# A field-interaction tower: the second half of the batch worked off in two quarters

### Which function is being tuned?

```python
e = jnp.stack([tbl_f[ids[:, f]] for f in range(32)], axis=1)      # 1024 x 32 x 64
rows, cols = np.triu_indices(32, k=1)                             # 496 pairs of fields
pij = jnp.einsum('bpe,dpe,bpd->bp', e[:, rows], kernel, e[:, cols])
z = pij @ W.T + b                                                 # 1024 x 256
h = jnp.concatenate([z, dense_ctx], axis=1)                       # 1024 x 272
h = jnp.maximum(h @ W_top1 + b_top1, 0.0)
h = jnp.maximum(h @ W_top2 + b_top2, 0.0)
y = h @ W_top3                                                    # 1024 x 1
```

### What was edited?

The list of pieces, first column and width, has four entries of 256 columns in place of two of 256 and one of 512. All else follows from that list: a step in the second half then has two units, a batch of sums four groups, a take four pairs, and the stream of matrices is loaded four times and not three.

```diff
-PIECES = ((0, 256), (256, 256), (512, 512))
+PIECES = ((0, 256), (256, 256), (512, 256), (768, 256))
```

### Where does the old version spend its time?

One profiled execution on the slowest core, in us unless ns is written; L12 is line 12 of the kernel. 1 busy time (PEld: TensorE's weight loads), 2 busy tenths in 40 slices (PEclk: granted clock), 3 DMA queues, 4 the chain that ended last, 5 costly groups with the idle time before them and its releaser, 6 DMA issues.

```text
span 466.2 us, 7691 instructions
## 1 busy us (share of the span) xinstructions
PE 431.8 (93%) x3296; PEld 222.8 (48%) x3296; DVE 302.7 (65%) x284; ACT 33.9 (7%) x53; POOL 241.9 (52%) x260
## 2 busy tenths in 40 slices
PE   0878997799999999999989999999999999989996
PEld 0545665467667677676533333333333333324442
DVE  0046767288878787888658788878798787860000
ACT  1120000000010000000100000000100000000222
POOL 5777777777447777777777777777400000000000
PEclk9999999799999999999989999999999999989999
DMA  7433344245434444445313232322211100000000
GB/s 258 122 70 101 101 110 120 49 111 127 119 91 119 118 118 118 116 120 125 90 48 96 69 75 71 74 71 74 63 45 47 45 1 0 1 0 0 1 0 0
DMA packets 24051, 35.94 MB, mean 77 GB/s; under 512 B 6321, under 2 KB 7089, under 8 KB 24018
## 3 DMA queue, kind: packets, MB, share of 16 engines
q1 hardware_dynamic: 15826, 27.05, 19.9%
q0 software_dynamic: 8192, 8.40, 9.4%
HBM read 35.43 MB, written 0.00 MB: 76 GB/s over the span
## 4 chain that ended last, share of the span: by engine, by line
PE 79%; POOL 12%; issue 5%; DMA 2%; DVE 2%; ACT 1%; ACTq 0%; DVEq 0%
PE banks L550 44%; PE row_sums L514 23%; POOL gathered L335 12%; PE banks L570 5%; PE banks L578 3%; PE banks L493 3%; DMA gathered<-in_tbl,ids_sb 2%; PE row_sums L570 1%; DVE products L431 1%; DVE products L437 1%; DMA ids_sb<-in_ids 0%; DVE products L439 0%; ACT fields L374 0%; ACT fields L385 0%; PE banks L585 0%
## 5 line engine op out<-in xcount | busy, mean ns | idle before, releaser
L335 POOL DMA_INDIRECT gathered<-in_tbl,ids_sb x256 | 241.7, 944 | 90.5 <-issue 74.7
L550 PE MATMUL banks<-fields,kernels 64*128 64x256 f32 (+1 forms) x1536 | 243.4, 460 | 1.9 <-DVE products L431 1.1
L550 PEld LDWEIGHTS banks<-fields,kernels 64*128 64x128 f32 x1536 | 140.7, 187 | 103.1 <-DVE products L425 41.8
L431 DVE TENSOR_TENSOR products<-banks,fields 128x1024 f32<-128x1024 f32 x116 | 134.6, 1216 | 52.7 <-PE banks L550 52.7
L425 DVE TENSOR_TENSOR products<-banks,fields 128x1024 f32<-128x1024 f32 (+1 forms) x128 | 144.3, 1184 | 33.5 <-PE banks L550 33.4
L514 PE MATMUL row_sums<-products,selector 128*32 128x256 f32 (+1 forms) x1488 | 122.5, 462 | 2.1 <-DVE products L439 2.1
L514 PEld LDWEIGHTS row_sums<-products,selector 128*32 128x32 f32 x1488 | 42.4, 111 | 67.5 <-issue 33.2
L493 PE MATMUL banks<-identity_sb,gathered 128*128 128x128 f32 x128 | 20.2, 287 | 25.8 <-DMA gathered<-in_tbl,ids_sb 24.7
L350 ACT ACTIVATE fields<-banks 128x1024 f32<-128x1024 f32 (+1 forms) x25 | 17.7, 717 | 252.0 <-PE banks L493 252.0
L493 PEld LDWEIGHTS banks<-identity_sb,gathered 128*128 128x128 f32 x128 | 13.8, 142 | 37.4 <-issue 14.6
L570 PE MATMUL banks<-sums,w_head 128*128 128x512 f32 x48 | 22.3, 614 | 0.0
(11 more groups left out here) (19 smaller groups left out, 23.1 us busy)
## 6 DMA issues: line engine op xcount, KB each, us to landing
kernels<-in_kernel_stream SPq DMA_DIRECT2D x96, 256.0 KB, 2.7
gathered<-in_tbl,ids_sb POOLq DMA_INDIRECT x256
fields<-in_w_top SPq DMA_DIRECT2D x1, 512.0 KB, 3.7
fields<-in_w_rows SPq DMA_DIRECT2D x1, 512.0 KB, 4.6
w_top_sb<-in_w_top SPq DMA_DIRECT2D x1, 512.0 KB
ids_sb<-in_ids SPq DMA_DIRECT2D x1, 128.0 KB, 2.2
identity_sb<-in_identity SPq DMA_DIRECT2D x1, 64.0 KB, 4.3
sums<-in_dense_t SPq DMA_DIRECT2D x4, 16.0 KB
```

The costliest lines, as they stand in the source:

```text
L335: nc.gpsimd.indirect_dma_start(gathered[:, slot, t, EMB * odd:EMB * (odd + 1)], None, tables[field], bass.IndirectOffsetOnAxis(ap=ids_sb[: ...
L431: nc.vector.tensor_tensor(made.rearrange("p (u c) w -> p u c w", c=2), inner[:, :, :, :], second.to_broadcast([P, 2, 2, width]), ALU.mult) ...
L550: last = matmul(bank_pair(FILL_OF_STEP[k])[:, chunk, width * i:width * (i + 1)], kernels[rows, load % KERNEL_SLOTS, at:at + P], fields[row ...
```

### How long did it take before?

| what | before |
|---|---|
| time, median of 3 runs | 469.27 us (467.57 to 469.39) |
| the profiled execution's own time | 468.04 us |
| its span in the trace | 466.2 us |
| TensorE (PE) busy | 431.8 us, 93% |
| VectorE (DVE) busy | 302.7 us, 65% |
| GpSimd (POOL) busy | 241.9 us, 52% |
| ScalarE (ACT) busy | 33.9 us, 7% |
| chain that ended last, largest shares | PE 79%, POOL 12% |
| bytes moved by DMA | 35.94 MB |

### Faster or slower?

The edit saved 0.9% of the run time.

The kernel with four quarters takes 464.09 us (median of 6 runs, 463.74 to 465.02); the kernel before took 468.40 in the runs beside it (467.24 to 469.39). The ratio is 0.991, with a 95% interval of 0.9889 to 0.9932: a gain of 4.3 us, small but clear of the noise.

A forecast was written before the change was run, and what follows sets the result against it. The prediction took TensorE to bound the kernel from about 90 us on. About 1 us at the joint, with the head's 2.9 us earlier start and about 1 us of slow passes, made about 4 us: 465.4 us, range 463.4 to 467.8.

The forecast's parts named there:

- the joint: Start of the second half: the 1.82 us gather wait at 234.36 goes, mostly given back in narrow steps, leaving about 1 us.
- the tail: Behind the last step: sums cover the 2.13 us wait, head starts 2.9 us earlier, about 1 us of slow passes goes.
- The second quarter as a template: Second half: each new quarter repeats the second quarter's 93.5 us, so the last step ends at 412.3 us.
- TensorE sets the time from 90 us on: Whole kernel from about 90 us: TensorE hardly idles until the tail, and both widths cost it the same per column.
- The way to the other side: Third take of each new quarter: 1.8 us gather wait plus 1.5 us slow passes, near 472 us; chance of slower 0.07.

### Why was the prediction right, and where its split was wrong?

The forecast was 465.4 us, 463.4 to 467.8, against 469.27 before; measured were 464.1 against 468.4. The total and the direction were right. Where the gain lies was not. Two places count: the joint, where the second half of the batch begins near 225 us, and the tail, behind the last step, where the last products are waited for, summed and handed to the head.

**The main cause.** At the joint the last piece of 512 columns ran into GpSimd's rate of gathers, and quarters of 256 columns do not. A gather takes 0.94 us and 0.30 more until the next, 1.25 us in all. For 512 columns a pair of fields needs 8 gathers, or 10 us, and the steps of a new piece ask for the first eight pairs within some 25 us. GpSimd could not begin early enough, since in the second quarter it stood still for 10.3 us, from 122.9 to 133.2, until a take (TensorE's transposes of gathered pairs) freed one of the eight gather slots. From there it had 32 gathers left of that quarter and 64 for these eight pairs: 96 x 1.25 = 120 us, so the last of them is issued by 253 us and lands near 255 (landing took 2.5 and 3.1 us where the chains of two traces show it), and TensorE made that take at 254 in both traces of the kernel before. With 12 slots it came 24.8 us behind the first take (226.22 to 251.00), which would be about 250 us here. A quarter of 256 columns needs half as many gathers for the same pairs, and no take behind 90 us waits for one. The number that shows the cause: with 12 gather slots and the wide piece kept, so that GpSimd is 10 us ahead, the kernel took 462.7 us against 468.6, and with 12 slots and the four quarters 464.4, as with 8 slots.

**The account by runs.** Taking away the joint's waits is worth 5.9 us (468.6 to 462.7, with 12 slots and the wide piece). Two quarters in place of a wide piece without waits cost 2.8 us (462.7 to 465.5, the latter with four quarters and the second to last batch of sums put back ahead of the last step, as before). The new order of the tail, with that batch behind the last step, is worth 1.4 us (465.5 to 464.1). Together this is the 4.5 us from 468.6 to 464.1; beside the kernel after, the kernel before took 468.4, and the gain is 4.3. The joint less what the quarters cost, 3.1 us (interval 2.0 to 4.2), is about two thirds of the gain, and the tail one third.

**Why the total came right all the same.** The forecast followed the path of the new kernel, and that held to 0.2 us: the last step was to end at 412.3 us and ended at 412.38, the head was to begin near 415.2 and began at 415.39. Only where the old kernel lost its time was read from one trace, and a second trace had the same span within 0.2 us with the losses in other places. That the one trace was typical in its span was luck.

**The second quarter as a template, 93.5 us for each new quarter: right.** The new quarters took 93.8 us (225.10 to 318.88) and 93.5 us (318.88 to 412.38).

**The joint: a gather wait of 1.82 us goes, most of that gain is given back in waits of the narrow steps, about 1 us is left. The size was wrong.** The premise was that TensorE sets the time from 90 us on; at the joint GpSimd does. The step that failed was to take one trace's stretch of 188.0 us, from the first transposes of the second half to the end of its last step, for what the kernel before does. A second trace of it showed 190.3 us, with gather waits of 1.62 and 2.37 us and not one of 1.82, and the 14 timed runs spread over 466.3 to 469.7 us. Without the joint's waits the spread is 1.0 us (wide piece, 12 slots) to 1.6 us (four quarters, 12 slots). By runs the joint leaves 3.1 us and not 1. That quarters give time back was right, and the term is 3.1 us by the traces too (184.2 us for the wide piece without waits, 187.3 for two quarters). About 1 us of it are the passes: 32 narrow ones take 3.65 us and 16 wide ones 3.63, the sums 1.86 and 1.85, each some 30 times. The rest would be waits for VectorE and ScalarE that come once in every quarter, such as the 0.37 us at the third take: in the chain of waits over this stretch the two engines hold 4.5% with two quarters and 1.4% with the wide piece and 12 slots. This is read from the traces and was not run by itself.

The Trainium skill, "TensorE: Matmul & The Clock Gate", section "Wait — 56ns, not 53.3ns?", gives back-to-back matmuls about 2.5 ns each over their columns at full clock. An estimate by that page would be 2.5 us for the 1,008 passes that two quarters make more than the wide piece (512 in the steps, 496 in the sums); the rows here show about 1 us, and they decide.

**The tail, said to give more than the joint, some 3 us, because the second to last batch of sums covers the wait for the last products: over-sized.** The mechanism was right: that batch did cover the wait, 2.13 us before and 0.15 after, and with four quarters and that batch put back ahead of the last step the wait was 1.56 us and the time 1.4 us longer. The error was to count the slow passes behind the old wait (made at a granted clock of 0.50 from 417 to 420 us), 0.75 us in the sums and about 1 us in the head, as part of every execution: in the second trace of the kernel before, and with the wide piece and 12 slots, the same wait of 2.13 us was followed by sums at full clock, 1.92 and 1.93 us.

**The way to the other side, each new quarter waiting for the gathers of its third take: did not come.** That take began 23.1 us behind its quarter's first one (225.10 to 248.23) and waited 0.37 us for VectorE, not for a gather. It was close: the last gather for it was issued at 245.19, 3.0 us ahead. With 12 slots the take waited the same 0.37 us for VectorE.

### What carries over to other kernels?

Where a piece of work starts by asking for much of its input, its width sets how far ahead the slowest supplier must be: count the supplier's work between the last moment when it was held up and the first need, and compare it with what the consumer does meanwhile. A wait seen once at such a joint can hide the next one behind it; a second trace of the unchanged kernel shows what belongs to the joint and what to one execution. If the buffers allow, more slots cure the wait without the cost of narrower work: the wide piece with 12 slots was 1.4 us faster than the four quarters, and with the second to last batch of sums moved behind the last step 2.2 us.

### What did the runs show of the hardware that was not expected?

The same idle time of TensorE drops its clock in one execution and not in another. Behind the wait of 2.13 us at the tail the granted clock was 0.50 from 417 to 420 us in the first trace of the kernel before, and 1.00 in the second trace and with the wide piece and 12 slots. At the gather waits it fell behind the 1.82 us of the first trace and the 1.78 us of the kernel with only the sums moved (0.78 and 0.75 from 234 to 237 us). In the second trace it did not fall behind the first wait (1.62 us), and fell behind the second (2.37 us). Windows of that second trace (stretch, its length, busy us and instructions of PE, PEld, DVE, ACT, POOL, then granted clock, DMA share, GB/s):

```profile
234.00:237.00 3.00, 3.00 (x27) 1.46 (x28) 1.21 (x2) 1.02 (x1) 2.38 (x3) 1.00 0.14 29
```

```profile
253.00:256.00 3.00, 1.78 (x12) 0.82 (x16) 0.40 (x1) 0.95 (x1) 2.12 (x3) 0.77 0.24 79
256.00:259.00 3.00, 3.00 (x20) 0.67 (x10) 0.00 (x0) 0.07 (x1) 2.36 (x3) 0.66 0.12 27
```

What decides it is not settled by these runs. In the two traces of the kernel before each fall cost about 1.5 us at the gather waits: 5.13 us for 16 passes of the steps in place of 3.7, and 3.42 us for 16 of the sums in place of 1.92.
